# One pipeline for memory flow, routing and shared expert, and shares of three and five batches in the first mixture

## The chip, the cores and the metric

The kernel runs on one core of a Trainium2 chip. The metric is the device time of one execution, in microseconds (us). TensorE is PE in the profile, VectorE DVE, ScalarE ACT, GpSimd POOL, and SP is the engine that issues most DMA transfers. Each engine runs its own instructions in the order in which they were written; between engines the kernel synchronises with semaphores (`wait_ge`, `then_inc`).

## The reference, cut to what matters

Eight sequences ("batches") of 512 rows of 128 values pass four layers, each with a residual and a layer norm: a memory recurrence, a mixture of experts, a state-space scan, and a second mixture. The change lies between the end of the recurrence and the end of the first mixture, and in the loops that run the experts in both mixtures.

```python
def _L0_ffn_ref(x, gate_w, beta, gate_proj_w, up_proj_w, down_proj_w, shared_gate_w, shared_up_w, shared_down_w):
...
    logits = xt @ gate_w.T
    _, idx = jax.lax.top_k(logits + beta, K)
    probs = jax.nn.sigmoid(jnp.take_along_axis(logits, idx, axis=-1))
    c = jnp.zeros((B, E), xt.dtype).at[jnp.arange(B)[:, None], idx].add(probs)
    g = jnp.einsum('bh,ehm->bem', xt, gate_proj_w)
    u = jnp.einsum('bh,ehm->bem', xt, up_proj_w)
    h = jax.nn.silu(g) * u
    eo = jnp.einsum('bem,emh->beh', h, down_proj_w)
    combined = jnp.einsum('beh,be->bh', eo, c)
    sg = jnp.einsum('bh,ehm->bem', xt, shared_gate_w)
    su = jnp.einsum('bh,ehm->bem', xt, shared_up_w)
    sh = jax.nn.silu(sg) * su
    shared_out = jnp.einsum('bem,emh->beh', sh, shared_down_w).sum(axis=1)
    return (combined + shared_out).reshape(B0, S0, H0)
```

K is 2 and E is 8; a row has 128 values, an expert 256 hidden ones. The four layers follow each other as `x = x + _layernorm(layer(_layernorm(x)))`.

## The kernel before, in words

A tile is 128 rows; a batch is 4 tiles, so there are 32 tiles.

**The memory flow.** `post_vector` (L802) gates the recurrence's output (DVE, L812 and L814, once for each of two groups of four batches) and then runs `flow_vector` (L832). Its step s takes the statistics of batch s of the branch; waits until ACT has normalised batch s-1 (`layer_norm`, L866, four ACT instructions at L870); adds it to `xres` (L845); takes the statistics of the sum; and copies the routing logits of batch s-4 from PSUM (L927). POOL turns each variance into 1/std (`rsqrts`, L186 and L190). ACT normalises the sum into `rows` (L870 too). PE transposes the four tiles (L968), ACT copies them out (L944), PE multiplies with the router (L976).

**The shared expert** follows once all eight batches have passed: `shared_tensor`, `shared_scalar`, `shared_vector`. For each batch: "up" on PE (L1115, four 128x512 products into four PSUM banks), Silu on ACT (L1151), the product on DVE (L1166), "down" on PE (L1124, eight products), a copy out on ACT (L1155). PE issues up(b+1) ahead of down(b), and up(b+1) waits for the product of batch b. There are two PSUM banks for down's result. Between the products DVE does the placing (`PLACING`, L1062): for each half ("share") of four batches it picks the two experts of each row, has PE count them (`rank`, L954), and computes each row's place in a list sorted by expert (`row_of`).

**The experts.** POOL scatters each tile's rows twice into `sorted_rows` in DRAM, one indirect DMA for each tile and choice (L1078), 32 for a share, 64 in all. A share of n tiles gives 2n+8 slots of 128 rows of one expert each, so 40 + 40 = 80 slots. `tiles_on` (L1177) writes the first 16 slots out and runs the rest as a hardware loop of four rounds of 16 slots; PE, ACT and DVE each have it. In slot s PE transposes tile s (L1215), multiplies gate and up of tile s-1 (L1220), transposes the hidden values of tile s-2 (L1230), multiplies down of tile s-3 (L1238). ACT copies (L1251, L1261) and takes Silu (L1256), DVE multiplies (L1274) and copies the result out (L1282). SP loads four tiles at a time (L1291) and stores four (L1295). The second mixture runs the same code with other weights.

**The gathers.** When a share's results are stored, POOL fetches them back tile by tile (L1091, two for each tile). Among the gathers of the last share it does the 1/std work of the next flow ("mixture"), at the tiles that `AHEAD` (L1084) names. DVE adds both choices to the shared expert's output (`combine`, L1335), and the flow goes on into the preparation of the scan, whose first step waits for all eight batches.

## Time and profile before

| | |
|---|---|
| median of 3 runs | 1148.1 us (1148.01 to 1148.99) |
| the profiled execution's own time | 1149.17 us |
| its span in the trace | 1147.4 us |
| busy: PE, DVE, POOL, ACT | 775.6, 739.6, 558.7, 550.0 us |
| chain that ended last | PE 36%, POOL 20%, DVE 18%, issue 15%, ACT 5%, DMA 3% |
| mean granted TensorE clock | 0.798 of full speed |

The busy numbers are averages over stages with different limits. The stages, read from the trace's order of time: preparation and recurrence to 202 us; memory flow and routing to 257; shared expert, placing and the first scatters to 312; experts of the first mixture 322 to 465; its last gathers and the mixture flow 469 to 582; the scan to 846; routing of the second mixture, its experts 948 to 1092, its gathers and the end to 1147.

### The profile page before, as it was taken

How to read it: one execution, taken by the hardware profiler on the slowest of the kernel's cores; microseconds unless marked ns; L12 is line 12 of the kernel's file. 1: busy time of each engine (PE TensorE's matmuls, PEld its weight loads, DVE VectorE, ACT ScalarE, POOL GpSimd, SP SyncE). 2: the span in 40 equal slices, each digit the busy share in tenths (PEclk: the TensorE clock that was granted, in tenths of full speed). 3: DMA queues.
4: the chain of work that ended last, by engine and by line, in shares of the span. 5: the costliest groups of instructions: out<-in, count | busy, mean ns of one | idle time of the engine just before them, and what ended most of it. 6: DMA issues, size and time to landing. Idle time of an engine off the chain costs nothing.

```text
span 1147.4 us, 16001 instructions
## 1 busy us (share of the span) xinstructions
PE 775.6 (68%) x3624; PEld 433.4 (38%) x3625; DVE 739.6 (64%) x2071; ACT 550.0 (48%) x1273; POOL 558.7 (49%) x615
## 2 busy tenths in 40 slices
PE   3573888558779999146548888888834209999900
PEld 3322555354546666122213233333314205666600
DVE  5667888766323333669559999999969643333363
ACT  1251111662235555247666666666645315555563
POOL 2102433342773072577217667666756477217164
PEclk9795555659979999668859999999975558999955
DMA  9300000000133242410000000000000013324222
GB/s 341 95 1 0 2 0 1 0 1 14 54 106 112 74 126 85 149 30 23 0 1 0 1 0 1 0 0 0 0 0 0 24 53 119 101 82 126 76 76 80
DMA packets 69854, 56.02 MB, mean 49 GB/s; under 512 B 5680, under 2 KB 65072, under 8 KB 69168
## 3 DMA queue, kind: packets, MB, share of 16 engines
q1 hardware_dynamic: 61328, 35.18, 10.3%
q0 software_dynamic: 8192, 16.79, 5.2%
q10 hardware_dynamic: 288, 3.54, 0.7%
q8 instruction: 17, 0.28, 0.1%
q14 instruction: 29, 0.24, 0.1%
HBM read 29.27 MB, written 26.21 MB: 48 GB/s over the span
## 4 chain that ended last, share of the span: by engine, by line
PE 36%; POOL 20%; DVE 18%; issue 15%; ACT 5%; DMA 3%; DVEq 0%; POOLq 0%; SPq 0%; ACTq 0%
PE bank L1220 12%; PE bank L1238 6%; POOL big L1091 5%; POOL sorted_rows L1078 5%; DVE scratch L1545 4%; POOL scratch L1618 4%; PE bank L1230 3%; POOL rstd L186 3%; DVE scratch L1571 2%; PE bank L1636 2%; PE bank L1215 2%; DVE st L157 2%; ACT big L870 2%; PE bank L349 1%; PE bank L343 1%
## 5 line engine op out<-in xcount | busy, mean ns | idle before, releaser
L1618 POOL TENSOR_TENSOR scratch<-scratch 128x512 f32<-128x512 f32 x128 | 162.5, 1270 | 111.8 <-DVE scratch L1545 109.2
L1091 POOL DMA_INDIRECT big<-made_rows,row_of x128 | 125.7, 982 | 181.5 <-DMA made_rows<-scratch 140.6
L1274 DVE TENSOR_TENSOR scratch<-scratch,bank 128x256 f32<-128x256 f32 x160 | 67.4, 421 | 207.2 <-ACT scratch L1256 207.2
L1636 PE MATMUL bank<-scratch,pk 128*128 128x512 f32 x256 | 149.5, 667 | 34.7 <-POOL scratch L1618 24.7
L1220 PE MATMUL bank<-experts_up,scratch 128*128 x320 | 168.8, 610 | 0.0
L1078 POOL DMA_INDIRECT sorted_rows<-big,row_of x128 | 123.6, 966 | 80.3 <-issue 37.8
L1545 DVE TENSOR_TENSOR_SCAN scratch<-bank,scratch 128x512 f32<-128x512 f32 x128 | 155.7, 1217 | 0.4
L186 POOL TENSOR_TENSOR rstd<-var,pow_c 128x4 f32<-128x4 f32 x72 | 77.8, 1081 | 80.5 <-DVE var L169 44.8
L1256 ACT ACTIVATE scratch<-bank 128x256 f32<-128x256 f32 x160 | 61.3, 383 | 97.7 <-PE bank L1220 97.6
L1594 ACT ACTIVATE scratch<-bank 128x512 f32<-128x512 f32 x128 | 76.2, 595 | 63.0 <-POOL scratch L1618 61.8
L1238 PE MATMUL bank<-experts_down,scratch 128*128 x640 | 98.8, 277 | 0.2
L1591 ACT ACTIVATE bank<-big,scratch 128x512 f32 (+1 forms) x128 | 87.8, 686 | 18.0 <-DVE scratch L1545 18.0
L1571 DVE TENSOR_TENSOR scratch<-big,bank 128x512 f32<-128x512 f32 x128 | 85.3, 667 | 5.8 <-PE bank L1651 5.8
L1238 PEld LDWEIGHTS bank<-experts_down,scratch 128*128 128x128 f32 x640 | 84.0, 191 | 1.6 <-issue 0.5
L1230 PEld LDWEIGHTS bank<-pk,scratch 128*128 128x128 f32 x320 | 43.8, 142 | 96.3 <-issue 62.6
L1636 PEld LDWEIGHTS bank<-scratch,pk 128*128 128x128 f32 x256 | 44.1, 203 | 86.2 <-POOL scratch L1618 67.5
L1215 PE MATMUL bank<-pk,scratch 128*128 128x128 f32 x160 | 45.2, 283 | 41.1 <-DMA scratch<-sorted_rows 38.6
L1251 ACT ACTIVATE scratch<-bank 128x128 f32<-128x128 f32 x160 | 44.3, 277 | 53.8 <-PE bank L1215 39.0
L870 ACT ACTIVATE big<-big,shift,rstd 128x128 f32<-128x128 f32 x128 | 52.2, 481 | 35.0 <-POOLq L196 34.6
L1230 PE MATMUL bank<-pk,scratch 128*128 128x128 f32 x320 | 62.3, 277 | 6.3 <-issue 5.7
L1261 ACT ACTIVATE scratch<-bank 128x256 f32<-128x256 f32 x160 | 60.7, 379 | 8.0 <-PE bank L1230 7.9
L968 PE MATMUL bank<-pk,big 128*128 128x128 f32 x64 | 17.8, 433 | 66.2 <-DVE big L1678 41.8
(259 smaller groups left out, 1463.8 us busy)
## 6 DMA issues: line engine op xcount, KB each, us to landing
scratch<-sorted_rows SPq DMA_DIRECT2D x40, 256.0 KB
made_rows<-scratch SPq DMA_DIRECT2D x40, 256.0 KB, 2.2
sorted_rows<-zeros SPq DMA_DIRECT2D x2, 2560.0 KB, 25.2
experts_up<-up ACTq DMA_DIRECT2D x1, 2304.0 KB, 10.6
xres<-x SPq DMA_DIRECT2D x4, 512.0 KB, 9.0
sorted_rows<-big,row_of POOLq DMA_INDIRECT x128, 2.2
big<-made_rows,row_of POOLq DMA_INDIRECT x128, 2.6
experts_up<-up SPq DMA_DIRECT2D x1, 2048.0 KB, 8.3
```

Of the source, the lines that this page charges most:

```text
L186: nc.gpsimd.tensor_tensor(rstd[:, lo:hi], var[:, lo:hi], pow_c[:, lo:hi], ALU.pow).then_inc(p_step, cp.one())
L1078: nc.gpsimd.indirect_dma_start(rows_d[n][h][:, :], bass.IndirectOffsetOnAxis(ap=row_of[:, k, t:t + 1], axis=0), src[k][:, t, :], None).the ...
L1091: nc.gpsimd.indirect_dma_start(dst[k][:, t, :], None, made_d[n][h][:, :], bass.IndirectOffsetOnAxis(ap=row_of[:, k, t:t + 1], axis=0)).the ...
L1220: nc.tensor.matmul(bank[:, GU + o, :], xT2[:, o, :], experts_up[:, e, :], start=True, stop=True).then_inc(sg("gu_done"), 1)
L1230: i = nc.tensor.transpose(bank[:, HT + o, c * P:(c + 1) * P], hb[:, o, c * P:(c + 1) * P], ident)
L1238: i = nc.tensor.matmul(bank[:, YB + o, 0:H], hTb[:, o, c * P:(c + 1) * P], experts_down[:, e, c, :], start=(c == 0), stop=(c == 1))
L1545: nc.vector.tensor_tensor_scan(sta[:, p], da[:, p], db[:, s % 4], 0.0, ALU.mult, ALU.add).then_inc(sg("state_ready"), 1)
L1571: nc.vector.tensor_tensor(db[:, s % 4], at_b(dt, b), bank[:, BB + s % 2, :], ALU.mult).then_inc(sg("db_ready"), 1)
L1591: nc.scalar.activation(da[:, s % 2], at_b(dt, b), ACT.Exp, scale=neg_a[:, 1, s:s + 1]).then_inc(sg("da_ready"), 1)
L1594: nc.scalar.activation(cs[:, s % 2], bank[:, CB + s % 2, :], ACT.Identity).then_inc(sg("cs_ready"), 1)
L1618: nc.gpsimd.tensor_tensor(yc[:, s % 4], sta[:, s % 2], cs[:, s % 2], ALU.mult).then_inc(sg("yc_ready"), 1)
L1636: nc.tensor.matmul(bank[:, Y_B, :], ident, yc[:, s % 4], start=(s == 0), stop=(s == STATE - 1)).then_inc(sg("y_summed"), 1)
```

## The change

It has five parts.

1. The memory flow, the routing and the shared expert of the first mixture become one pipeline: `front_vector`, `front_scalar`, `front_tensor`, `front_gpsimd`. Step s of each engine holds a piece of several batches. The router's transposes, its logits and the result of "down" have one PSUM bank each in place of two.
2. The first mixture has shares of three and five batches (12 and 20 tiles, 32 and 48 slots, 24 and 40 scatters, 24 and 40 gathers). The second keeps four and four.
3. The Sigmoid of all logits and the two shares' weights (`weights`) come after the placing, at the end of the front.
4. `tiles_on` writes all 80 slots out, on every engine and in both mixtures; PE reads each slot's expert number once.
5. SP's loads and stores are written out as well. A load that begins a share stands behind the store ahead of it.

```diff
-SHARES = (4, 4)
...
+SHARES = (Shares(3,5), Shares(4, 4))
...
+        PLACE_LAG = 4
...
+        RANK_B = (1, 6)
+        UP_B, DOWN_B = 4, 3
...
+        def front_vector(v, gated):
+            branch, fresh = {}, {}
+            v.sem_inc(sg("hs_ready"), 1)
+            for s in range(BATCH + 6):
+                if s < BATCH:
+                    gated(s)
+                    branch[s] = moments(v, s * TPB, (s + 1) * TPB, eps=rms_eps)
+                if 0 <= s - 1 < BATCH:
+                    b = s - 1
...
+                    v.wait_ge(sg("normed"), n_normed[0])
+                    vdo(v, nc.vector.tensor_tensor(xres[:, four, :], xres[:, four, :], o_all[:, four, :], ALU.add))
+                    stats(v, xres, b)
+                    fresh[b] = moments(v, b * TPB, (b + 1) * TPB)
+                if 0 <= s - PLACE_LAG < BATCH:
+                    logits_out(v, 0, s - PLACE_LAG)
+                if 0 <= s - 6 < BATCH:
+                    b = s - 6
+                    v.wait_ge(sg("sgs_ready"), b + 1)
+                    if b >= 2:
+                        v.wait_ge(sg("sd_done"), b - 1)
+                    nc.vector.tensor_tensor(hs[:, b % 2], sgs[:, :, :], bank[:, UP_B + 2:UP_B + 4, :],
+                                            ALU.mult).then_inc(sg("hs_ready"), 1)
+                h = places_at(0, s, PLACE_LAG)
+                if h is not None:
...
+                    for step in PLACING:
+                        step(v, 0, h)
...
+            v.wait_ge(sg("pr_ready"), 1)
+            for h in range(SHARES[0].n):
+                weights(v, 0, h)
...
+        def front_scalar(act):
...
+            for s in range(BATCH + 8):
+                if 0 <= s - 1 < BATCH:
+                    act.wait_ge(sg("rstd_ready"), branch[s - 1])
+                    layer_norm(o_all, o_all, s - 1).then_inc(sg("normed"), 1)
+                if 0 <= s - 2 < BATCH:
+                    act.wait_ge(sg("rstd_ready"), fresh[s - 2])
+                    layer_norm(rows, xres, s - 2).then_inc(sg("xa_ready"), 1)
+                if 0 <= s - 3 < BATCH:
+                    b = s - 3
+                    act.wait_ge(sg("xa_turned"), b + 1)
+                    nc.scalar.activation(turned(0, b), bank[:, T0, :], ACT.Identity).then_inc(sg("xb_ready"), 1)
+                if 0 <= s - 5 < BATCH:
+                    b = s - 5
+                    act.wait_ge(sg("su_done"), b + 1)
+                    act.wait_ge(sg("hs_ready"), b + 1)
+                    nc.scalar.activation(sgs[:, :, :], bank[:, UP_B:UP_B + 2, :], ACT.Silu).then_inc(sg("sgs_ready"), 1)
+                if 0 <= s - 8 < BATCH:
+                    b = s - 8
+                    act.wait_ge(sg("sd_done"), b + 1)
+                    nc.scalar.activation(o_all[:, b * TPB:(b + 1) * TPB, :],
+                                         bank[:, DOWN_B, :].rearrange("p (j c) -> p j c", j=TPB), ACT.Identity
+                                         ).then_inc(sg("acc_ready"), 1)
+            act.wait_ge(sg("lg_out"), BATCH)
+            nc.scalar.activation(pr[:, :, :], lg[:, :, :], ACT.Sigmoid).then_inc(sg("pr_ready"), 1)
...
+        def front_tensor(pe):
...
+            for s in range(2, BATCH + 7):
+                if 0 <= s - 3 < BATCH:
+                    b = s - 3
+                    pe.wait_ge(sg("xb_ready"), b + 1)
+                    if b >= 1:
+                        pe.wait_ge(sg("lg_out"), b)
+                    logits(pe, 0, b, L0B)
+                if 0 <= s - 2 < BATCH:
+                    b = s - 2
+                    pe.wait_ge(sg("xa_ready"), b + 1)
+                    if b >= 1:
+                        pe.wait_ge(sg("xb_ready"), b)
+                    turn(pe, 0, b)
+                if 0 <= s - 7 < BATCH:
+                    b = s - 7
+                    pe.wait_ge(sg("hs_ready"), b + 2)
+                    if b >= 1:
+                        pe.wait_ge(sg("acc_ready"), b)
+                    for j in range(TPB):
...
+                    i.then_inc(sg("sd_done"), 1)
+                h = places_at(0, s, PLACE_LAG)
+                if h is not None:
+                    rank(pe, 0, h)
+                if 0 <= s - 4 < BATCH:
+                    b = s - 4
+                    pe.wait_ge(sg("o_gated"), GROUPS * TPB)
+                    pe.wait_ge(sg("hs_ready"), b + 1)
+                    for c in range(4):
...
+                    i.then_inc(sg("su_done"), 1)
...
+        def front_gpsimd(pool):
+            for s in range(BATCH + 1):
+                flow_gpsimd(s, False)
+                if s == BATCH - 1:
+                    scatter_tiles(pool, 0, 0, SHARES[0].t[0], SHARES[0].t[0] + 3, [rows, rows])
+            scatter_tiles(pool, 0, 0, SHARES[0].t[0] + 3, SHARES[0].t[1], [rows, rows])
+            for h in range(1, SHARES[0].n):
+                scatter_tiles(pool, 0, h, SHARES[0].t[h], SHARES[0].t[h + 1], [rows, rows])
...
-        PLACING = (first_choice, second_choice, weights, count_rows, sorted_places, tile_experts)
...
+        PLACING = (first_choice, second_choice, count_rows, sorted_places, tile_experts)
...
-        def tiles_on(eng, slot):
-            for m in range(ROUND):
-                slot(m, m, 0)
-            with eng.Fori(1, SLOTS // ROUND) as r:
-                for m in range(ROUND):
-                    slot(r * ROUND + m, m, r)
-            for m in range(LAG):
-                slot(SLOTS + m, m, SLOTS // ROUND)
+        def tiles_on(slot):
+            for s in range(SLOTS + LAG):
+                slot(s, s % ROUND, s // ROUND)
...
+            for k in range(SLOTS // 4):
+                held = 4 * (k + 2) in sh.at
+                if k + 2 < SLOTS // 4 and not held:
+                    load(k + 2)
+                store(k)
+                if k + 2 < SLOTS // 4 and held:
+                    load(k + 2)
```

**PE, the shared expert.** Before, from its second "up" on (L1115 is up, L1124 down, L954 the count of the first share):

```order
L1115 MATMUL bank<-big,experts_up 128x512 [waits hs_ready]
L1115 MATMUL bank<-big,experts_up 128x512 x3
L1124 MATMUL bank<-experts_down,scratch 128x128 [waits acc_ready,hs_ready]
L1124 MATMUL bank<-experts_down,scratch 128x128 x7
L954 MATMUL bank<-scratch,pk 128x128 [waits hot_ready]
L954 MATMUL bank<-scratch,pk 128x128
L1115 MATMUL bank<-big,experts_up 128x512 [waits hs_ready]
L1115 MATMUL bank<-big,experts_up 128x512 x3
```

Here a "down" stands right behind an "up", and nothing else is between them but the count. Now the same place of the program, the steps 8 and 9 of the front (L1112 are logits, L1107 the router's transposes, L1041 down, L1052 up):

```order
L1112 MATMUL bank<-pk,big 128x8 [waits lg_out,xb_ready]
L1112 MATMUL bank<-pk,big 128x8 x3
L1107 MATMUL bank<-pk,big 128x128 [waits xb_ready,xa_ready]
L1107 MATMUL bank<-pk,big 128x128 x3
L1041 MATMUL bank<-experts_down,scratch 128x128 [waits acc_ready,hs_ready]
L1041 MATMUL bank<-experts_down,scratch 128x128 x7
L1052 MATMUL bank<-big,experts_up 128x512 [waits hs_ready,o_gated]
L1052 MATMUL bank<-big,experts_up 128x512 x3
L1112 MATMUL bank<-pk,big 128x8 [waits lg_out,xb_ready]
L1112 MATMUL bank<-pk,big 128x8 x3
```

The logits and the transposes of later batches have moved in between, and each down is that of three batches earlier than the up behind it.

**ACT, the Silu of batches 2 and 3.** Before, ACT in the last steps of the memory flow (L870 normalises, L944 copies the transposed rows):

```order
L870 ACTIVATE big<-big,shift,rstd 128x128 [waits rstd_ready]
L870 ACTIVATE big<-big,shift,rstd 128x128 x3
L870 ACTIVATE big<-xres,shift,rstd 128x128 [waits rstd_ready]
L870 ACTIVATE big<-xres,shift,rstd 128x128 x3
L944 ACTIVATE big<-bank 128x512 [waits xa_turned]
L1348 ACTIVATE scratch<-scratch 128x128 [waits lg_out]
L870 ACTIVATE big<-big,shift,rstd 128x128 [waits rstd_ready]
```

Now, in steps 7 and 8 of the front (L888 normalises, L1003 copies, L1008 is Silu, L1012 the copy of down's result):

```order
L1008 ACTIVATE scratch<-bank 128x1024 [waits hs_ready,su_done]
L888 ACTIVATE big<-big,shift,rstd 128x128 [waits rstd_ready]
L888 ACTIVATE big<-big,shift,rstd 128x128 x3
L888 ACTIVATE big<-xres,shift,rstd 128x128 [waits rstd_ready]
L888 ACTIVATE big<-xres,shift,rstd 128x128 x3
L1003 ACTIVATE big<-bank 128x512 [waits xa_turned]
L1008 ACTIVATE scratch<-bank 128x1024 [waits hs_ready,su_done]
L1012 ACTIVATE big<-bank 128x512 [waits sd_done]
```

The Silu has moved in front of the next batch's normalising.

**POOL, the last gathers of the first mixture.** Before, from the wait for the last stores on (L1091 gathers, L186 and L190 are the 1/std work):

```order
L1091 DMA big<-made_rows,row_of 128x128 [waits made1,made0]
L1091 DMA big<-made_rows,row_of 128x128
L186 TENSOR_TENSOR rstd<-var,pow_c 128x4 [waits var_ready]
L190 TENSOR_TENSOR shift<-neg_mean,rstd 128x4 [waits p_step]
L1091 DMA big<-made_rows,row_of 128x128 [waits p_step]
L1091 DMA big<-made_rows,row_of 128x128 x5
L186 TENSOR_TENSOR rstd<-var,pow_c 128x4 [waits var_ready]
L190 TENSOR_TENSOR shift<-neg_mean,rstd 128x4 [waits p_step]
```

Now (L1237 gathers):

```order
L1237 DMA big<-made_rows,row_of 128x128 [waits made1,made0]
L1237 DMA big<-made_rows,row_of 128x128
L205 TENSOR_TENSOR rstd<-var,pow_c 128x4 [waits var_ready]
L209 TENSOR_TENSOR shift<-neg_mean,rstd 128x4 [waits p_step]
L1237 DMA big<-made_rows,row_of 128x128 [waits p_step]
L1237 DMA big<-made_rows,row_of 128x128 x7
L205 TENSOR_TENSOR rstd<-var,pow_c 128x4 [waits var_ready]
L209 TENSOR_TENSOR shift<-neg_mean,rstd 128x4 [waits p_step]
```

The second share starts at tile 12 in place of 16, so it has 40 gathers in place of 32, and the 1/std pieces have moved apart.

## Rows read from the trace of the kernel before

**Rows 1.** DVE's timeline, memory flow: start us, us, engine line operation [idle before].

```profile
233.90 0.18 DVE L927 COPY scratch<-bank 128x32 f32<-128x32 f32 x1
...
235.46 0.69 DVE L845 TENSOR_TENSOR xres<-xres,big 128x512 f32<-128x512 f32 x1
...
237.65 0.18 DVE L927 COPY scratch<-bank 128x32 f32<-128x32 f32 x1
```

**Rows 2.** The timeline of ACT in the memory flow.

```profile
237.46 1.64 ACT L870 ACTIVATE big<-big,shift,rstd 128x128 f32<-128x128 f32 x4
```

**Rows 3.** The timelines of PE, ACT and DVE in the shared expert.

```profile
257.51 5.19 PE L1115 MATMUL bank<-big,experts_up 128*128 128x512 f32 x8 [0.43 <-DVEq L1160]
...
265.07 3.70 PE L1115 MATMUL bank<-big,experts_up 128*128 128x512 f32 x8 [2.37 <-DVE scratch L1166]
...
268.60 1.95 PE L1124 MATMUL bank<-experts_down,scratch 128*128 128x128 f32 x16
...
268.80 1.02 ACT L1151 ACTIVATE scratch<-bank 128x1024 f32<-128x1024 f32 x1 [5.05 <-PE bank L1115]
...
270.69 0.60 ACT L1155 ACTIVATE big<-bank 128x512 f32 x1 [0.86 <-PE bank L1124]
...
269.86 1.22 DVE L1166 TENSOR_TENSOR scratch<-scratch,bank 128x1024 f32<-128x1024 f32 x1 [0.76 <-ACT scratch L1151]
```

**Rows 4.** The table of stretches, shared expert: busy, (instructions), granted clock, DMA share, GB/s.

```profile
257.00:312.00 55.00, 46.60 (x201) 28.51 (x200) 30.06 (x93) 14.56 (x18) 26.24 (x27) 0.97 0.10 32
```

**Rows 5.** The timeline of DVE in the placing of the first share.

```profile
264.93 0.28 DVE L1322 TENSOR_TENSOR scratch<-scratch,pk 128x128 f32<-128x128 f32 x1
...
268.81 0.29 DVE L1008 TENSOR_TENSOR scratch<-scratch 128x128 f32<-128x128 f32 x1
...
272.28 0.76 DVE L1027 TENSOR_TENSOR_SCAN scratch<-pk,bank 128x16 f32<-128x16 f32 x8
...
279.17 0.18 DVE L1059 CAST expert_of<-scratch 128x40 int32<-128x40 f32 x1
```

**Rows 6.** The chain at the experts' start, and PE's timeline behind it.

```profile
319.67 2.57 DMA scratch<-sorted_rows
...
323.54 1.95 PE L1220 MATMUL bank<-experts_up,scratch 128*128 x2
```

**Rows 7.** DVE's timeline, products of the experts; last two: second mixture's ends.

```profile
325.94 0.42 DVE L1274 TENSOR_TENSOR scratch<-scratch,bank 128x256 f32<-128x256 f32 x1 [17.48 <-ACT scratch L1256]
...
329.81 0.42 DVE L1274 TENSOR_TENSOR scratch<-scratch,bank 128x256 f32<-128x256 f32 x1 [1.53 <-ACT scratch L1256]
...
349.43 0.42 DVE L1274 TENSOR_TENSOR scratch<-scratch,bank 128x256 f32<-128x256 f32 x1 [1.01 <-ACT scratch L1256]
...
462.84 0.42 DVE L1274 TENSOR_TENSOR scratch<-scratch,bank 128x256 f32<-128x256 f32 x1 [1.15 <-ACT scratch L1256]
...
952.10 0.42 DVE L1274 TENSOR_TENSOR scratch<-scratch,bank 128x256 f32<-128x256 f32 x1 [20.72 <-ACT scratch L1256]
...
1089.40 0.42 DVE L1274 TENSOR_TENSOR scratch<-scratch,bank 128x256 f32<-128x256 f32 x1 [1.17 <-ACT scratch L1256]
```

**Rows 8.** The timelines of SP and PE between two slots.

```profile
384.77 0.39 SPq L1295 DMA_DIRECT2D made_rows<-scratch  x1
...
385.66 0.27 PE L1215 MATMUL bank<-pk,scratch 128*128 128x128 f32 x1
```

**Rows 9.** The timelines of POOL and DVE in the last gathers.

```profile
493.11 0.94 POOL L1091 DMA_INDIRECT big<-made_rows,row_of  x1 [0.30 <-issue]
...
539.69 2.32 DVE L1335 SCALAR_TENSOR_TENSOR big<-big,gain 128x128 f32<-128x128 f32 x8 [0.53 <-DMA big<-made_rows,row_of]
```

**Rows 10.** The timeline of ACT ahead of the scan.

```profile
581.84 1.28 ACT L1477 ACT_TABLE_LOAD   x1
...
583.13 3.62 ACT L1477 ACTIVATE big<-big 128x4096 f32<-128x4096 f32 x1
```

416 lines of the change are left out of this document (190 added, 226 removed).

## The prediction

> **What bounds the kernel now.** I read the page first, then the chain of waits, then the timelines of single engines stage by stage, because the change touches stages whose limits differ.
>
> In the memory flow DVE is the limit. From one copy of logits to the next it needs 3.75 us a batch [rows 1]. It never waits there for ACT's normalising of the batch before, since ACT is just ahead (1.64 us for it [rows 2]). In the shared expert the limit is a ring of three engines [rows 3]: PE's up 3.70, ACT's Silu 1.02, DVE's product 1.22, and the next up waits for that product: 6.07 us with 0.13 for the three hand-overs (the Silu starts 0.03 behind up's end, the product 0.04 behind the Silu's; the third I take as 0.06). PE's down (1.95) and ACT's copy (0.60) lie beside it, and DVE's placing lies in the shadow of up. The granted clock is 0.97 there [rows 4], so almost all at the higher of its two levels, 2.4 GHz; only the first up, after a stretch at the lower, took 5.19 [rows 3].
>
> The scatters of share 0 end the front before: the last load lands 2.57 after 319.67, and the first product of gate and up starts at 323.54 [rows 6]. In the experts PE has no gap: twelve slots take 19.62 us (329.81 to 349.43), 1.635 each [rows 7]. Behind them POOL is the limit: a gather is 0.94 plus 0.30 of issue [rows 9], and DVE's last combine waits for the last gather's DMA [rows 9].
>
> **Front.** I lay the new order out in the durations of the rows. Up to DVE's step 4 nothing moves; it ends with the copy at 233.90 to 234.08 [rows 1]. Then PE, in its order, does the logits of batch 1 (now behind that copy, for there is one bank), the transposes of batch 2, up(0). The first two I put at 2.7 us, an estimate from the same pieces at the lower clock; up(0) takes 5.19 as the first up did: 242.0.
>
> Now the new order on ACT costs. Silu(0) stands ahead of the normalising of batch 5, and DVE's step 6 waits for that: 242.0 + 1.03 + 1.66 = 244.7. DVE adds and takes statistics, 2.3 us (235.46 to the end of the copy at 237.65 [rows 1]); the product of batch 0 ends at 248.2. up(1) waits for it. PE has idled over 4 us by then, so I put up at 6.0: above the 5.19 of a PE that had worked before, below 7.4, double of 3.70, if all of it ran at the lower level [rows 3]. It ends at 254.3; logits, transposes and the count follow to 256.4, an estimate. DVE's placing of share 0 needed that count: its second half with the expert numbers is 5.9 for 16 tiles (272.28 to 279.35 less a product of 1.14 [rows 5]), 5.4 for 12: 261.9. Its step 7 costs 3.75 and the product 1.2: 266.9. Again: up(2) 6.0, Silu, normalising, 2.3, product: 279.2. Where a batch cost DVE 3.75, steps 6 to 8 take 41 us in all.
>
> up(3), after a shorter gap, I put at 4.2: 283.5. From here the normalising is out of the way, and a longer ring holds. The product of batch b waits for down(b-2) (`sd_done`), that stands behind up(b) on PE and waits for the copy of down(b-3) (`acc_ready`, one bank), and this copy stands behind Silu(b) on ACT. So up 3.70, Silu 1.03, copy 0.60, down 1.90, product 1.22, hand-overs 0.15: 8.6 where it was 6.07. Logits and transposes (1.5 at this clock) fit beside Silu and copy. The product of batch 5 ends at 283.5 + 4.9 + 2 x 8.6 = 305.6.
>
> Then DVE places share 1 before it touches the product of batch 6, and up(7) waits for that product. First half 4.2 (264.93 to 269.10 [rows 5]), 4.6 at 20 tiles: 310.2. up(6) ended at 309.4; Silu(6), copy, down(4) and the count end at 313.6. Second half 6.5: 320.1; product 321.3; up(7), cold, 327.3. The last downs alternate with copies in the one bank: Silu and copy 1.6, down(5) 1.9, then twice 2.45: down(7) ends at 335.8, its copy at 336.4. The Sigmoid needs another table: load 1.28 [rows 10] and 0.4 of work; then the first transposed tile is copied, and gate and up of tile 0 start at 338.6. Before: 323.54. That is +15.1; the first two slots then run at the full pace and not at 329.81 - 325.94 - 3.27 = 0.6 above it [rows 7]. Front: +14.5.
>
> Bounds: with every up at 3.70, 8.9 less: +5.6. With the five slow ups at 7.4, 9.4 more: +24.
>
> ACT's load is 1.28, and the next activation starts 0.01 behind it [rows 10]. The Trainium skill's "ScalarE: Activation LUTs", section "What ACT_TABLE_LOAD costs", adds a drain of about 1380 ns, 2.66 us a switch; by it the front would be 1.4 longer. The trace shows no such gap, so it stays out of the sum.
>
> **Written-out slots.** Between the first and the last product lie 79 intervals. At 1.635 they are 129.2; they took 462.84 - 325.94 = 136.9 and 1089.40 - 952.10 = 137.3 [rows 7]. Less 0.7 at the ends of the first mixture and nothing in the second, the four seams of each hardware loop cost 7.0 and 8.1. The first 16 slots were written out before and ran at 1.635 without a stall (329.81 to 349.43 [rows 7]), so I take the whole: -15.1. No row shows 80 slots written out; the other bound is 0, or a loss as large.
>
> The skill's "Runtime: NRT & Kernel Launch", section "Instruction fetch mechanics", says that code is streamed in order and that a taken branch out of the window waits for a fetch. By it straight code is no slower and the whole -15.1 stands; no run here shows it yet.
>
> **The held load.** The load that begins share 1 stands behind a store. The store starts at 384.77 and takes 0.39, one slot's transpose ahead of 385.66 being the one that needs the load [rows 8]. Issue at 385.2 and 2.57 of flight [rows 6] give 387.9: PE stands 2.3 in each mixture: +4.6. Bounds: 0, if SP does not wait for the store, and 6 for both with slower flights.
>
> **Gathers.** POOL makes the last 32 gathers and the 1/std work in one row, and its end sets the combine of batch 7. With 40 it is 8 x 1.24 = +10.0. Before, the eight lay in the experts' shadow. Bounds: 0 and 11.
>
> **Nothing.** Scatters of share 1 (40, each as long as a gather: 50) start when it is placed, about 319, and end near 371; the load needs them near 391. Weights behind the Sigmoid (2.6 us on DVE) lie beside the first slot. The second mixture's routing, the scan and the preparation are as before.
>
> **Sum.** 14.5 - 15.1 + 4.6 + 10.0 = +14.0. On the profiled execution's own 1149.17 that is 1163.2; it stands 1.1 above the median, so I forecast 1148.1 + 14.0 = 1162.
>
> **Rivals.**
> - Overlap wins (the other side). The scatters of share 0 start right after step 7 on POOL; by my own lay-out the last 18 follow the statistics at 278.0 and the 1/std of 2 us: with 1.24 each and 2.2 of flight (as long as the page's median for them) they are there by 304, and the load lands near 306.5, 15.8 before 322.24 (319.67 + 2.57 [rows 6]). If PE got through the front by then, the front gives -15.8: 1148.1 - 15.8 - 15.1 + 4.6 + 10.0 = 1132. For it: PE's own work for a batch is 3.7 + 1.9 + 1.5 = 7.1, 57 for eight, and it starts 20 us earlier than before. Against: each of the waits named above is in the order of the instructions. It decides from the point where up(7) ends before 300.
> - Par. The ring stays near 6.07 and the placing is hidden, so experts start as before: 1148.1 - 0.5 = 1148.
> - Unrolled code does not pay (its seams return as other stalls): 1162 + 15 = 1177.
> - The low clock through the ring: three more ups by 3.7 each, five downs by 1.9 each, and 9.4 above: 1192. Against: in before's ring the clock was 0.97 with PE at work 46.60 of 55.00 us, 85% [rows 4]; in the new one it is 7.1 of 8.6, 82%.
>
> **Chances.** Forecast 0.70, its own range 1151 to 1173 (front from +5.6 to +22, the loads' bounds within). Overlap 0.12, par 0.08, unrolled code 0.05, low clock 0.05. A difference under 0.2% (2.3 us) can't be told from none: faster 0.12, same 0.08, slower 0.80. The range 1147 to 1177 takes in par and the unrolled rival.
>
> **What would show it.** In the profile after: DVE's idle time before the add of L968 in steps 6 to 8, ended by ACT's normalising, 5 us and more each; products of DVE (L978) 8.6 apart for batches 3 to 5; a gap on PE of 7 us ahead of the last up (L1052); the first L1300 near 338; L1352 at 1.635 throughout, but for one interval of 3.9 at slot 32 and one at slot 40 of the second mixture; 40 gathers and a stretch from the experts' last store to the scan about 10 longer. The forecast is wrong if the first L1300 comes before 330, if the intervals show seams, or if POOL waits inside its last gathers.

## The result: slower by 1.9%, and the profile after

The changed kernel takes 1172.1 us (median of 4 runs, 1168.4 to 1172.9) where the kernel before took 1148.5 beside it: ratio 1.0193, 95% interval 1.0165 to 1.0221. The forecast was 1162, with a range of 1147 to 1177. The profiled execution has a span of 1170.2 us, 22.8 more than before. Busy times hardly moved (PE 777.4, DVE 737.5, POOL 557.1, ACT 550.4 us), so the time is in the waits. The chain that ended last is, by engine:

```profile
PE 38%; DVE 21%; POOL 17%; issue 13%; ACT 6%; DMA 3%; DVEq 1%; POOLq 0%; SPq 0%; ACTq 0%
```

First the shared expert in the new front, on PE (start us, us, engine, line, operation, idle time before it and what ended it; L1052 is up, L1041 down, L1107 the router's transposes, L1295 and L1300 the experts' first transposes and products):

```profile
238.69 5.20 PE L1052 MATMUL bank<-big,experts_up 128*128 128x512 f32 x8
...
250.17 6.35 PE L1052 MATMUL bank<-big,experts_up 128*128 128x512 f32 x8 [5.00 <-DVE scratch L978]
...
268.69 5.62 PE L1052 MATMUL bank<-big,experts_up 128*128 128x512 f32 x8 [10.47 <-DVE scratch L978]
...
280.59 6.50 PE L1052 MATMUL bank<-big,experts_up 128*128 128x512 f32 x8 [3.21 <-DVE scratch L978]
...
292.28 3.67 PE L1052 MATMUL bank<-big,experts_up 128*128 128x512 f32 x8 [1.48 <-DVE scratch L978]
...
296.60 0.63 PE L1107 MATMUL bank<-pk,big 128*128 128x128 f32 x4
297.64 2.02 PE L1041 MATMUL bank<-experts_down,scratch 128*128 128x128 f32 x16 [0.41 <-ACT big L1012]
301.14 3.67 PE L1052 MATMUL bank<-big,experts_up 128*128 128x512 f32 x8 [1.48 <-DVE scratch L978]
...
325.69 6.14 PE L1052 MATMUL bank<-big,experts_up 128*128 128x512 f32 x8 [7.75 <-DVE scratch L978]
...
339.12 2.02 PE L1041 MATMUL bank<-experts_down,scratch 128*128 128x128 f32 x16 [0.78 <-ACT big L1012]
340.98 0.38 PE L1295 MATMUL bank<-pk,scratch 128*128 128x128 f32 x2
343.82 1.61 PE L1300 MATMUL bank<-experts_up,scratch 128*128 x2 [2.46 <-ACT scratch L1329]
```

Every up but the first waits for DVE's product of the batch before. Five of the eight ran at 5.2 to 6.5 us, the last four of these behind gaps of 3.2 to 10.5; only three, behind gaps of 1.48, ran at 3.67. The granted clock was 0.56 over the up of 6.50 and 1.00 over that at 292.28. The same place before had one slow up and seven at 3.70 [rows 3]. From 292.28 to 301.14 a batch takes 8.86, where it was 6.07; down waits for ACT's copy in between. The mean over the stretch that stood in [rows 4] with a clock of 0.97 and PE at work for 46.60 of 55.00 us shows now PE at work for 35.16 us and a clock of 0.84 (the columns are those of [rows 4]):

```profile
257.00:312.00 55.00, 35.16 (x156) 22.34 (x156) 19.14 (x74) 15.74 (x32) 27.37 (x30) 0.84 0.11 38
```

DVE in the same front (L968 adds the normalised branch, L978 is the product, L1398 begins the placing of share 1, L1209 ends it):

```profile
246.52 0.69 DVE L968 TENSOR_TENSOR xres<-xres,big 128x512 f32<-128x512 f32 x1 [5.36 <-ACT big L888]
...
276.94 0.69 DVE L968 TENSOR_TENSOR xres<-xres,big 128x512 f32<-128x512 f32 x1 [8.40 <-ACT big L888]
...
290.91 1.22 DVE L978 TENSOR_TENSOR scratch<-scratch,bank 128x1024 f32<-128x1024 f32 x1 [2.80 <-PE bank L1041]
...
308.64 1.22 DVE L978 TENSOR_TENSOR scratch<-scratch,bank 128x1024 f32<-128x1024 f32 x1 [2.80 <-PE bank L1041]
309.78 0.32 DVE L1398 TENSOR_TENSOR scratch<-scratch,pk 128x160 f32<-128x160 f32 x1
...
324.23 0.19 DVE L1209 CAST expert_of<-scratch 128x48 int32<-128x48 f32 x1
324.33 1.21 DVE L978 TENSOR_TENSOR scratch<-scratch,bank 128x1024 f32<-128x1024 f32 x1
```

The three waits of the forecast stand there: for ACT's normalising behind the Silu, for down(b-2) behind ACT's copy, and 14.5 us of placing ahead of the product of batch 6. The longest interval between products is another one, 18.5 us from batch 0 to batch 1: the placing of share 0 lies in it in one piece.

In the experts the products of DVE (L1352) are 1.64 apart, but for the first two intervals and the place where share 1 begins. DVE there, and SP's queue at the same place:

```profile
395.02 0.42 DVE L1352 TENSOR_TENSOR scratch<-scratch,bank 128x256 f32<-128x256 f32 x1 [1.01 <-ACT scratch L1334]
...
401.30 0.42 DVE L1352 TENSOR_TENSOR scratch<-scratch,bank 128x256 f32<-128x256 f32 x1 [5.66 <-ACT scratch L1334]
...
403.71 0.42 DVE L1352 TENSOR_TENSOR scratch<-scratch,bank 128x256 f32<-128x256 f32 x1 [1.26 <-ACT scratch L1334]
...
394.51 2.01 SPq L1379 DMA_DIRECT2D scratch<-sorted_rows  x2
```

and the chain of waits there (start us, us, what), with the time from the load's issue to its landing:

```profile
394.51 4.07 DMA scratch<-sorted_rows
```

Where the 22.8 us are, term by term (each from the two traces, rounded, so that they add up to 22.9; the front is counted from the first sum of squares, at 206.25 before and 208.21 after):

| | forecast | measured |
|---|---|---|
| stages ahead of the front (same code) | 0 | +2.0 |
| front, to the first gate and up (117.3 to 135.6) | +15.1 | +18.3 |
| slots of the first mixture without the held load (136.9 to 128.9) | -7.0 | -8.0 |
| slots of the second (137.3 to 129.75) | -8.1 | -7.6 |
| held loads (5.4 and 3.55) | +4.6 | +9.0 |
| last product of the first mixture to the first of the second | +10.0 | +9.8 |
| rest | -0.6 | -0.6 |

### The profile page after: what moved, and what is told of

Read it like the earlier page. It is cut to its first block, busy times and chain, and to the rows that moved or that the text cites. A ratio compares the mean times of both kernels' runs of the same rounds, so it can differ in the third digit from the quotient of the medians.

```text
span 1170.2 us, 15111 instructions
## 1 busy us (share of the span) xinstructions
PE 777.4 (66%) x3624; PEld 433.5 (37%) x3624; DVE 737.5 (63%) x2071; ACT 550.4 (47%) x1274; POOL 557.1 (48%) x615
## 4 chain that ended last, share of the span: by engine, by line
PE 38%; DVE 21%; POOL 17%; issue 13%; ACT 6%; DMA 3%; DVEq 1%; POOLq 0%; SPq 0%; ACTq 0%
PE bank L1300 12%; POOL big L1237 6%; PE bank L1316 6%; DVE scratch L1610 5%; DVE scratch L1636 4%; PE bank L1052 3%; POOL scratch L1683 3%; PE bank L1308 3%; POOL rstd L205 3%; POOL sorted_rows L1224 2%; PE bank L1295 2%; ACT big L888 2%; DVE st L176 1%; PE bank L362 1%; PE bank L1041 1%
## 5 line engine op out<-in xcount | busy, mean ns | idle before, releaser
L1237 POOL DMA_INDIRECT big<-made_rows,row_of x128 | 125.4, 980 | 191.5 <-DMA made_rows<-scratch 150.8
L1352 DVE TENSOR_TENSOR scratch<-scratch,bank 128x256 f32<-128x256 f32 x160 | 67.4, 421 | 190.6 <-ACT scratch L1334 188.5
L1300 PE MATMUL bank<-experts_up,scratch 128*128 x320 | 168.9, 610 | 2.5 <-ACT scratch L1329 2.5
L205 POOL TENSOR_TENSOR rstd<-var,pow_c 128x4 f32<-128x4 f32 x72 | 76.5, 1063 | 102.9 <-DVE var L188 52.3
L888 ACT ACTIVATE big<-big,shift,rstd 128x128 f32<-128x128 f32 x128 | 52.2, 482 | 43.4 <-POOLq L215 43.0
L1295 PE MATMUL bank<-pk,scratch 128*128 128x128 f32 x160 | 44.5, 279 | 34.0 <-DMA scratch<-sorted_rows 33.7
L1052 PE MATMUL bank<-big,experts_up 128*128 128x512 f32 x64 | 40.8, 796 | 30.9 <-DVE scratch L978 30.9
## 6 DMA issues: line engine op xcount, KB each, us to landing
sorted_rows<-zeros SPq DMA_DIRECT2D x1, 3072.0 KB, 29.8
```

The source lines that it names most:

```text
L205: nc.gpsimd.tensor_tensor(rstd[:, lo:hi], var[:, lo:hi], pow_c[:, lo:hi], ALU.pow).then_inc(p_step, cp.one())
L1237: nc.gpsimd.indirect_dma_start(dst[k][:, t, :], None, made_d[n][h][:, :], bass.IndirectOffsetOnAxis(ap=row_of[:, k, t:t + 1], axis=0)).the ...
L1300: nc.tensor.matmul(bank[:, GU + o, :], xT2[:, o, :], experts_up[:, e, :], start=True, stop=True).then_inc(sg("gu_done"), 1)
```

## The experiments

Each kernel ran beside the kernel before; ratios are to it, and the changed kernel stands at 1.0193. "Front" is again the time from the first sum of squares to the first gate and up in the run's trace: 117.3 before, 135.6 in the changed kernel. It came out at 117.3, 117.3, 117.2 in three traces with the old front, and at 135.6, 135.6 and 135.5 in three with the new one, while its start moved by up to 3.6 us between runs; the +2.0 of the table lies within that. So it tells fronts apart more sharply than the whole time does.

**Written-out slots alone.** In the kernel before:

```diff
-            with eng.Fori(1, SLOTS // ROUND) as r:
-                for m in range(ROUND):
-                    slot(r * ROUND + m, m, r)
...
+            for s in range(SLOTS + LAG):
+                slot(s, s % ROUND, s // ROUND)
```

> The kernel before with one edit: all 80 slots of both mixtures written out on PE, ACT and DVE; front, shares, SP's loop and gathers as before. Theory: the seams of the hardware loops go and nothing takes their place. In the trace of the changed kernel the 79 intervals of DVE's product, less the stall at slot 32, take about 128.9 and 129.7 where they took 136.9 and 137.3, so 15.5 us go: 1133, ratio 0.9865. Rival: the written-out code paid only together with the rest (SP's written-out loads, one read of the expert number a slot), the seams come back as other stalls: 1141 or more.

Measured: 1142.7, ratio 0.9955 (0.9941 to 0.9968). The 79 intervals take 133.7 and 132.2, so 8.2 of the 15 us went in the trace. The whole time fell by 5.2 (3.7 to 6.8). At each sixteenth slot an interval of 2.1 to 2.6 and one of 1.8 stayed. PE there (L1210 transposes, L1215 is gate and up, L1225 the hidden values):

```profile
350.01 1.02 PE L1215 MATMUL bank<-experts_up,scratch 128*128 x2
351.56 0.44 PE L1225 MATMUL bank<-pk,scratch 128*128 128x128 f32 x2 [0.53 <-issue]
```

PE waits for nothing that the profile shows: "issue". At every sixteenth slot the slot code makes three reads of earlier tiles' expert numbers, whether there is a loop or not: two are made a second time, and that of the tile before comes late, ahead of the slot's first work.

**Written-out slots, and one read of each expert number.**

```diff
-                    if has(s, 1) and has(s, 3):
-                        loaded[-1] = expert(s - 1)
...
-                if has(s, 0) and m < ROUND - 1:
-                    loaded[m] = expert(s)
-                if has(s, 3) and m - 3 not in loaded:
-                    loaded[m - 3] = expert(s - 3)
+                if has(s, 0):
+                    loaded[s] = expert(s)
```

> The kernel before with all 80 slots written out on PE, ACT and DVE, and in addition each slot's expert number read once by PE (before, at every sixteenth slot, three more reads). The run with written-out slots alone kept one interval of 2.1 to 2.6 and one of 1.8 at each of the four places. Theory: these are the repeated register reads on PE; without them the intervals are 1.64 throughout, 79 take 128.8, and the time is 1133 to 1134 (ratio 0.987). Rival: they come from SP's hardware loop or from code fetch, which this leaves as it is: no change against 1142.7.

Measured: 1134.7, ratio 0.9859 (0.9843 to 0.9876). 129.6 and 128.7, with no interval over 1.95, and those only at the start. So by the traces the seams were half the loop (8.2) and half these reads (7.6). The sum is sure, 15.8 in the traces and 16.2 (14.1 to 18.1) in the whole time; the division is less so, since the whole times put 5.2 on the loop and 11.0 on the reads. SP's loop, still there, leaves no stall in the intervals.

**The load ahead of the store.** In the changed kernel:

```diff
-                if k + 2 < SLOTS // 4 and not held:
+                if k + 2 < SLOTS // 4:
                     load(k + 2)
                 store(k)
-                if k + 2 < SLOTS // 4 and held:
-                    load(k + 2)
```

> The changed kernel with the load of the next four tiles always ahead of the store, also where a share begins. Theory: the stall of PE at slot 32 of the first mixture (intervals of 6.28 and 2.41 in place of 1.64, 5.4 in all) and at slot 40 of the second (5.19, 3.6) goes: 9.0 us less than the changed kernel, 1163. Rival: the load of share 1 waits for its scatters anyway and the stall stays in the first mixture: 3.6 less, 1168.

Measured: 1159.7, ratio 1.0091 (1.0062 to 1.0120); the trace has 128.85 and 128.74 for the two mixtures, with the front unchanged at 135.6. Both stalls are gone, 134.29 + 133.30 - 128.85 - 128.74 = 10.0 us. Of these 9.0 lie at the stalls and 1.0 in the first two intervals of the second mixture. By the ratios the whole time fell by 11.7, give or take 5.

**Shares of four and four in the changed kernel.**

```diff
-SHARES = (Shares(3,5), Shares(4, 4))
+SHARES = (Shares(4, 4), Shares(4, 4))
```

> The changed kernel with shares of four and four batches in the first mixture too. Theory: eight fewer gathers behind the experts, 10 us less; the placing of share 1 ahead of product 6 is shorter (16 tiles in place of 20, about 1.6), that of share 0 longer (16 in place of 12, about 1.5) and its 32 scatters lie in the shadow of the front (experts start at 343 either way). So 1162, and the stall of the held load moves to slot 40. Rival: the 32 scatters end behind the front and the experts start later by more than 5: 1167 or more.

Measured: 1161.2, ratio 1.0095 (1.0078 to 1.0112). The front stays at 135.5: the 32 scatters of share 0 end at 319.4, in the shadow of the ring. So in this kernel the new shares bought nothing: the way from the last product of the first mixture to the first of the second is 489.5 again, as before, and not 499.1.

**The Silu one step later on ACT.**

```diff
-                if 0 <= s - 5 < BATCH:
-                    b = s - 5
+                if 0 <= s - 6 < BATCH:
+                    b = s - 6
                     act.wait_ge(sg("su_done"), b + 1)
```

> The changed kernel with ACT's Silu of a batch one step later, so that it stands behind the next batch's normalising and no longer ahead of it. Theory: DVE's idle times ahead of its add (5.36 and 8.40 us in the changed kernel) go, and the copy of down's result is now issued ahead of the Silu of the batch on which the next down depends, so the ring of 8.86 us becomes 7.0 to 8.0: about 7 us from the stalls and 5 to 7 from the ring, first gate and up near 330 where it is 343.8; 1158. Rival: DVE then waits for the Silu itself just as long, since up takes 5 to 6 us at the lower clock there: not over 4 us less, 1168.

Measured: 1159.7, ratio 1.0102 (1.0075 to 1.0129), front 124.7 (-10.9). DVE's add waits for no normalising any more; its product waits 3.3 for the Silu at batch 0:

```profile
245.38 1.22 DVE L978 TENSOR_TENSOR scratch<-scratch,bank 128x1024 f32<-128x1024 f32 x1 [3.26 <-ACT scratch L1008]
...
273.97 1.22 DVE L978 TENSOR_TENSOR scratch<-scratch,bank 128x1024 f32<-128x1024 f32 x1 [2.15 <-PE bank L1041]
```

Counted from the front's start, product 0 ends at 41.9 (41.8 in the changed kernel) and product 2 at 70.5 (72.2). So the waits of 5.36 and 8.40 are gone and only 1.7 us came of it, for others took their place: at batch 0 the router's copy and a table load of 1.28 now stand ahead of the Silu, and product 2 waits 2.15 for the first down. 2.8 came from up(3), which ran at 3.67 and not at 6.50, and the rest from the ring and the end of the front. The ring comes to 8.21 where logits and transposes lie in it and to 7.83 without the transposes, as expected. The gain of the front is 1 to 3 less than expected, and it isn't where it was expected; the second and third up were still slow (5.14 and 6.71).

**Down one step earlier on PE, its copy out ahead of the Silu on ACT.**

```diff
+                if 0 <= s - 7 < BATCH:
+                    b = s - 7
+                    act.wait_ge(sg("sd_done"), b + 1)
...
                 if 0 <= s - 5 < BATCH:
                     b = s - 5
...
-                if 0 <= s - 8 < BATCH:
-                    b = s - 8
-                    act.wait_ge(sg("sd_done"), b + 1)
...
-                if 0 <= s - 7 < BATCH:
-                    b = s - 7
+                if 0 <= s - 6 < BATCH:
+                    b = s - 6
                     pe.wait_ge(sg("hs_ready"), b + 2)
```

> The changed kernel with down one step earlier on PE (ahead of the up two batches later in place of three) and ACT's copy of its result one step earlier and ahead of the Silu. Theory: the ring through the one bank of down is broken: the products of batches 3 to 5 come 7.1 us apart (PE's own work for a batch) where they came 8.86 apart, product 7 comes 8.4 behind product 6 and not 11.3, and only one down is left behind the last product where there were three with copies between: 5 + 3 + 2 = 10 us less, 1162. DVE's idle times ahead of its add stay. Rival: what sets the pace is up at the lower clock and the placing, and the ring is as long through the Silu: not over 3 us less, 1169.

Measured: 1159.5, ratio 1.0100 (1.0073 to 1.0127), front 121.8 (-13.8). PE:

```profile
290.90 3.60 PE L1052 MATMUL bank<-big,experts_up 128*128 128x512 f32 x8
...
295.62 1.95 PE L1041 MATMUL bank<-experts_down,scratch 128*128 128x128 f32 x16
297.40 3.60 PE L1052 MATMUL bank<-big,experts_up 128*128 128x512 f32 x8
```

A batch takes 6.50 here and PE does not wait in it: its own work is the limit, and the ring of 8.86 is gone. The gain is 3.8 above the 10 expected.

**The placing of share 1 in three pieces,** behind the products of batches 5, 6 and 7:

```diff
+                h = places_at(0, s - 1, PLACE_LAG)
+                if h == 1:
+                    count_rows(v, 0, h)
+                    sorted_places(v, 0, h)
+                h = places_at(0, s - 2, PLACE_LAG)
+                if h == 1:
+                    tile_experts(v, 0, h)
```

> The changed kernel with DVE's placing of share 1 in three pieces: both choices behind product 5, count and places behind product 6, expert numbers behind product 7. Theory: product 6 no longer stands behind 14.5 us of placing (309.78 to 324.33), product 6 comes 8.9 behind product 5 and product 7 as much behind product 6, and PE is not idle for 7.75 ahead of the last up, so that this runs at 3.7 and not 6.1: 15.7 - 8.9 + 2.4 = 9 us less, 1163. Rival: the gap is only moved, since the count waits for PE and the products behind it wait as long: not over 3 less, 1169.

Measured: 1160.1, ratio 1.0094 (1.0075 to 1.0113), front 126.5 (-9.2). The products are 8.86 apart to the last one, and the last up takes 3.67 in place of 6.14.

**All three together,** on ACT so:

```diff
-                if 0 <= s - 5 < BATCH:
-                    b = s - 5
-                    act.wait_ge(sg("su_done"), b + 1)
...
                 if 0 <= s - 8 < BATCH:
                     b = s - 8
...
+                if 0 <= s - 6 < BATCH:
+                    b = s - 6
+                    act.wait_ge(sg("su_done"), b + 1)
```

> The changed kernel with all three edits of the front: Silu a step later, down a step earlier with the copy out ahead of the Silu, placing of share 1 in pieces. Shares 3 and 5 and the held load as in the changed kernel. Theory: the three waits lie in a row and the gains add: product 2 ends at 275 as with the late Silu, then the products come 6.5 apart as with the early down, product 7 ends near 307, and the first gate and up start at 313 where it is 343.8: 1141. Rival: PE's own work or the scatters then set the start (24 scatters, done by 300, and the first load), or the gains overlap: first gate and up at 325 and 1153.

Measured: 1149.9, ratio 1.0003 (0.9989 to 1.0016), front 116.3: -19.4, where the sum of the three is -33.9. It lies between the expectation and its rival: the gains don't add, nor do they overlap as far as the rival had it. A part of the reason is in ACT's order (L1013 is the router's copy, L1017 the copy of down's result, L1024 Silu):

```profile
284.60 0.60 ACT L1013 ACTIVATE big<-bank 128x512 f32<-128x512 f32 x1 [5.94 <-PE bank L1117]
285.09 0.59 ACT L1017 ACTIVATE big<-bank 128x512 f32<-128x512 f32 x1
285.57 1.03 ACT L1024 ACTIVATE scratch<-bank 128x1024 f32<-128x1024 f32 x1
```

The Silu now stands behind two copies, and the first waits for transposes that PE does after up. With the Silu a step later, its place among the copies decides, and products 2 to 4 are 9.6 apart, where the early down alone had 6.5. That is 6.3 of the 14.5 us by which the sum was missed; the rest was not taken apart.

**The copy one step earlier still, with shares of four and four, and the load ahead of the store.**

```diff
-                if 0 <= s - 8 < BATCH:
-                    b = s - 8
+                if 0 <= s - 7 < BATCH:
+                    b = s - 7
                     act.wait_ge(sg("sd_done"), b + 1)
```

> The run with the three edits of the front, with two more: shares of four and four, the load always ahead of the store; and the copy of down's result one step earlier than there (right behind the router's copy of step b+7), since in that run down of batch 1 still waited 1.27 us for a copy that stood behind the router's. Theory: eight gathers less (-10), the held loads gone (-9 to -11), the products of batches 3 to 5 at 6.5 apart in place of 9.6 (-6 to -9): 1150 - 28 = 1122. Rival: the 32 scatters of share 0 now end behind the front (placed near 264, 32 x 1.24 and the 1/std work = 45, first load 3: 312 and more) and set the start: 1128 to 1132.

Measured: 1148.1, ratio 0.9982 (0.9968 to 0.9995), front 133.4: a miss by 26 us, and not by the rival's cause, since the scatters were done at 315.8, before the front. In this order the Silu of batch b stands behind the copy of batch b-1, and so behind a down that PE does after up(b):

```profile
298.70 0.60 ACT L1017 ACTIVATE big<-bank 128x512 f32<-128x512 f32 x1 [1.19 <-PE bank L1051]
299.19 1.02 ACT L1024 ACTIVATE scratch<-bank 128x1024 f32<-128x1024 f32 x1
```

The whole path up, logits, transposes, down, copy, Silu, product is serial, and from product 2 on they come 10.1 to 12.7 apart. The front is 17.1 longer than in the run before, and that took what the gathers (10) and the loads (10) gave. The 17.1 is not the copy's alone, since the first share is larger here too.

**The same, with the placing of share 0 in pieces and the Sigmoid behind the experts; then with shares of three and five.**

```diff
-            act.wait_ge(sg("lg_out"), BATCH)
-            nc.scalar.activation(pr[:, :, :], lg[:, :, :], ACT.Sigmoid).then_inc(sg("pr_ready"), 1)
...
             experts_scalar(act, 0)
+            act.wait_ge(sg("lg_out"), BATCH)
+            nc.scalar.activation(pr[:, :, :], lg[:, :, :], ACT.Sigmoid).then_inc(sg("pr_ready"), 1)
```

> As the run with shares of four and four and the fixed front, with two more edits: the placing of share 0 in three pieces too, behind products 1 to 3 (in place of 13 us in one piece on DVE, while PE idles 10.5 us and falls to the lower clock), and the Sigmoid with the weights behind the experts instead of ahead of them. Theory: PE is fed from product 1 on: 6 to 9 us less; the table load of 1.28 and the Sigmoid of 0.4 leave the way between the last down and the first gate and up, and Silu's reload goes: 2 less; together 8 to 11 below the run without them, 1112 to 1114. Rival: the scatters of share 0 start later by the pieces and now set the start of the experts: 0 to 3 less.

> The same as the run before it, with shares of three and five batches. Theory: the eight gathers more behind the experts cost 10 us; the eight scatters fewer ahead of them give back only what the scatters delay the experts' start. If the front sets the start, it is 10 us slower than shares of four and four; if the scatters set it, the difference is near 0. Rival: the earlier placing keeps PE fed and at the higher clock, and it is faster by 2 or more.

Measured: 1150.2, ratio 0.9998 (0.9979 to 1.0017), front 132.4; and 1149.3, ratio 1.0001 (0.9984 to 1.0019), front 123.3. The first shows nothing of the gain expected. The second is par with it, as if the scatters set the experts' start. But they end at 321.1 and 296.0, long before the first gate and up at 340.4 and 328.1. The front itself is 9.1 shorter, which pays for the eight gathers. ACT's last normalising tells the cause, first with four and four, then with three and five:

```profile
287.64 1.65 ACT L888 ACTIVATE big<-xres,shift,rstd 128x128 f32<-128x128 f32 x4 [15.61 <-POOLq L215]
```

```profile
272.80 1.65 ACT L888 ACTIVATE big<-xres,shift,rstd 128x128 f32<-128x128 f32 x4 [3.90 <-POOLq L215]
```

POOL makes the last 1/std only behind its first six scatters, and these wait for the placing of share 0. With shares of four and four (L1229 scatters, L205 is the 1/std):

```profile
278.66 1.22 POOL L1229 DMA_INDIRECT sorted_rows<-big,row_of  x1 [24.42 <-DVE row_of L1205]
...
286.21 1.06 POOL L205 TENSOR_TENSOR rstd<-var,pow_c 128x4 f32<-128x4 f32 x1
```

A larger first share is placed a batch later, POOL waits, ACT waits for POOL, and the Silu stands behind. With the smaller one ACT waits 11.7 less and product 3 ends 6.4 sooner after the front's start. So this wait, and not the eight fewer scatters, made the most of the 9.1.

**The order set right.** This is the kernel of the run before, with shares of three and five, with two moves on ACT and nothing else changed. ACT's step is now: both normalisings, the copy of down's result of two batches earlier than the Silu's, Silu, the router's copy. Against the changed kernel:

```diff
-                if 0 <= s - 3 < BATCH:
-                    b = s - 3
-                    act.wait_ge(sg("xa_turned"), b + 1)
...
-                if 0 <= s - 5 < BATCH:
-                    b = s - 5
-                    act.wait_ge(sg("su_done"), b + 1)
...
                 if 0 <= s - 8 < BATCH:
                     b = s - 8
...
+                if 0 <= s - 6 < BATCH:
+                    b = s - 6
+                    act.wait_ge(sg("su_done"), b + 1)
...
+                if 0 <= s - 3 < BATCH:
+                    b = s - 3
+                    act.wait_ge(sg("xa_turned"), b + 1)
```

> The changed kernel with the front's order set by what the last runs showed, shares of three and five kept: on ACT, in each step, both normalisings, then the copy of down's result of two batches earlier, then the Silu, then the router's copy; down a step earlier on PE; both placings in three pieces between the products; the load always ahead of the store; Sigmoid and weights behind the experts. In the runs with shares of 4 and 4 the copy was put one step too early: the Silu of batch b stood behind the copy of batch b-1, so behind down(b-1), logits and transposes, which PE does after up(b), and the products came 10.1 apart where no logits are left and 11.4 and more before. Theory: nothing of PE's after up(b) stands ahead of Silu(b) now, so the products come about 7.1 apart (PE's own work) and 6.1 to 6.5 at the end; product 7 near 296, the 24 scatters and the first load there near 297, the first gate and up near 300 where it is 323.5 before and 343.8 in the changed kernel; slots at 1.63 with no stall, 15.5 less than before; gathers 10.8 more: 1149 - 24 - 15.5 + 10.8 = 1120, ratio 0.975, below the 0.9859 of the kernel before with written-out slots and one read. Rival: the pieces of the placing lie between the products and DVE or the lower clock sets the pace (products 8 to 9 apart), first gate and up at 312 to 316: 1134, par with that kernel.

Measured: 1122.4 (1119.5 to 1123.9), ratio 0.9767 (0.9745 to 0.9790), front 95.0: 22.3 shorter than before and 40.6 shorter than in the changed kernel. The two moves on ACT alone made it 28.3 shorter (123.3 in the run before it). The time and the first gate and up (302.1) are near the expectation. The products, expected about 7.1 apart, are 7.5 to 10.8 apart up to product 4 and 6.1 to 6.5 behind it. From product 0 to product 1 it is 8.6 where it was 18.5. PE (L1057 is up, L1046 down, L1010 the copy of down's result):

```profile
245.30 3.67 PE L1057 MATMUL bank<-big,experts_up 128*128 128x512 f32 x8 [1.29 <-DVE scratch L978]
...
253.83 3.67 PE L1057 MATMUL bank<-big,experts_up 128*128 128x512 f32 x8 [1.38 <-DVE scratch L978]
...
261.37 3.67 PE L1057 MATMUL bank<-big,experts_up 128*128 128x512 f32 x8 [0.80 <-DVE scratch L978]
...
269.96 3.75 PE L1046 MATMUL bank<-experts_down,scratch 128*128 128x128 f32 x16 [3.64 <-ACT big L1010]
273.51 4.27 PE L1057 MATMUL bank<-big,experts_up 128*128 128x512 f32 x8
...
280.69 3.60 PE L1057 MATMUL bank<-big,experts_up 128*128 128x512 f32 x8
```

All ups but the first and the one at 273.51 are at 3.6 to 3.7. One wait is left. ACT stood 8.27 us until POOL had the last 1/std, as in the two runs above:

```profile
267.69 1.65 ACT L888 ACTIVATE big<-xres,shift,rstd 128x128 f32<-128x128 f32 x4 [8.27 <-POOLq L215]
```

It wasn't tried to move that work. Nor were shares of four and four tried in this order: the 24 scatters are issued by 291.0, the first load at 292.2, and its first tile is used at 301.0. Eight scatters more at 1.26 each would put that load near 302, an estimate, and the start some 4 us later, and the placing would come a batch later too; whether this is less than the ten us of gathers saved is open. The 79 intervals take 129.6 and 129.55. At slot 32 one of 3.15 is left, since the experts start so early that the scatters of share 1 end (348.2) only just before their load. This is the idea of the change, a pipeline through the whole front, in an order that keeps PE fed.

## Why the prediction was right, and where it missed

**Direction and mechanism.** The waits that were named are in the trace. Counted from the front's start, which came 2.0 later in this run, within the spread of runs, the products of batches 0, 1 and 2 ended at 250.0, 268.6 and 280.5, where the forecast shifted by 2.0 says 250.2, 268.9 and 281.2. The longer ring was put at 8.6 and is 8.86. Three experiments, each on one of the waits, gained 10.9, 13.8 and 9.2 us of front. For the ring and the placing of share 1 that bears the mechanism out. For the first wait it does so only in part: with the Silu behind the normalising, DVE's waits of 5.36 and 8.40 went, but product 2 came only 1.7 sooner. The lay-out had the right times there, but other pieces stood nearly as late as the one it named. The placing of share 0, in the forecast's sum too, was not taken apart in the changed kernel's order. The overlap rival's point, up(7) ending before 300, was missed by 32 us; in the last run, with the same pieces in another order, up(7) ends at 296.6.

**The total.** 1172.1 is ten above the forecast and just inside the narrower range of 1151 to 1173. The misses are the front (+3.2), the held load (+4.4) and the start of the front (+2.0), all on one side; they did not cancel.

**Front, +15.1 against +18.3.** The term that was mis-sized is up(3): "after a shorter gap, I put at 4.2". It took 6.50 behind a gap of 3.21. Another 0.7 is the ring (8.86 for 8.6, up to product 5), 0.2 the last up, and 0.8 the tail, where down and copy alternate at 2.80 and not at 2.45: to 2.02 and 0.60 come hand-overs of 0.18. Against these stands product 2, which was 0.7 earlier than forecast. (The 9.4 of the upper bound is 9.6 by its own terms, 5 x 7.4 less 27.4.)

**The held load, +4.6 against +9.0, above the bound of 6.** The time of issue was right: the load went out half a microsecond ahead of the need, as in the forecast. The term that was mis-sized is the flight, taken as 2.57 from [rows 6]. It took 4.07 in the first mixture and 3.88 in the second. In five other traces with the held load it was 3.2 to 3.5 in the first mixture, so the profiled execution had a slow one; another load is issued right behind in both this trace and that of [rows 6], and so isn't the difference. In the last run a load with no store right ahead of it (the last 5.2 us earlier) took 3.62. What makes these flights longer than 2.57 stays open. The early down and the last run:

```profile
380.22 3.29 DMA scratch<-sorted_rows
```

```profile
349.47 3.62 DMA scratch<-sorted_rows
```

Behind the stall PE was slow, which the sum had at nothing: the next gate and up took 2.00 and 1.13 in place of 1.02, and DVE's next interval was 2.41. One flight, read at one place, was too thin a ground for a bound of 6.

**Written-out slots, -15.1 against -15.6.** The sum came out, but its step, that the four seams were the cost of each hardware loop, was half wrong. Without the loop 8.2 went, and 7.6 with the repeated reads of the expert number, which the change removed in another line of its diff. That the sum came out was luck in this respect: the change happened to remove both. The term was given to the edit that was most visible. The Trainium skill's "Runtime: NRT & Kernel Launch" ("Instruction fetch mechanics") has code streamed in order, so that by it straight code is no slower; the trace agrees, 80 slots at 1.63 to 1.64 in either mixture with no stall but the held load's and the first two intervals.

**Gathers, +10.0 against +9.8.** As the rows had it: eight by 1.24. The run with equal shares gave 10.9 us of the whole time back and left the front alone.

**Table loads.** In the changed kernel the Sigmoid's load runs from 341.80 for 1.28 and the Sigmoid starts at 343.09, so again with nothing between. The drain of about 1380 ns of the Trainium skill's "ScalarE: Activation LUTs" ("What ACT_TABLE_LOAD costs") does not show here, and the forecast was right to leave it out.

## What to carry to other kernels

When two stages become one pipeline, write down for each instruction what stands ahead of it on its engine, and walk round each ring that this closes: here two moves on ACT, one copy a step later and another behind the Silu, were worth 28.3 us of front with nothing else changed. Choose the shares of a split from what sets its two ends in that kernel: a smaller first share pays only when the scatters or the placing hold up the start. And before giving a seam to the loop, look whether the code at the seam does something else as well.

## What the runs showed that was not expected

- Behind a gap of 3.2 us on PE the next up ran at 6.50 in one kernel and at 5.19 in another, in place of 3.67, and gaps of 4 to 12 gave 5.14 to 6.73. The gap alone doesn't tell: in the run with shares of three and five ahead of the last, ups behind the same 2.95 took 3.67 once and 5.3 to 6.6 otherwise. In the changed kernel five of eight ups were slow: 29.8 us together, where five at 3.67 take 18.4. In the last run, with gaps of 0.8 to 1.4, they stayed at 3.67, and the granted clock from 240 to 300 is 0.94, where it is 0.78 in the changed kernel.
- The three extra or late register reads on PE at a sixteenth slot, which the profile shows only as "issue", cost 7.6 us at eight places by the traces, about 1 us a place.
- Gains in the front do not add: 10.9, 13.8 and 9.2 apart, 19.4 together.
- A wait of 5.36 and one of 8.40, both on the chain that ended last, could be taken away for a gain of 1.7.
